# The scan's input term: u kept in token order, every eighth column read by TensorE

## Chip, cores and metric

One core of a Trainium2 chip runs the kernel. The metric is the device time in microseconds (us) of one execution. TensorE is called PE in the rows (its weight loads PEld), VectorE DVE, ScalarE ACT, GpSimd POOL and SyncE SP.

## What is computed

A block of a network on 4096 tokens of 256 channels: first a state-space layer, then a mixture-of-experts attention. The part that matters here is the input term `Bu` of the scan.

```python
proj = h @ W_in                       # 4096 x 768
data, gate = proj[..., :384], proj[..., 384:]
conv = sum(xp[:, j:j + seq, :] * conv_w[:, j] for j in range(3))
u = silu(conv)                        # conv * sigmoid(conv), 4096 x 384
Bu = einsum('bti,si->tbs', u, Bm)     # 4096 x 16
# state = state @ M + Bu[t], t = 0, 1, ...   (M is 16 x 16)
y = einsum('tbs,is->bti', states, Cm)
out = sigmoid(gate) * y @ W_out
```

After it, for each token, 16 experts' q, k and v projections are weighted and summed, and attention over all 4096 tokens follows.

## The kernel before

The 4096 tokens are worked in 8 blocks of 512. The first stage runs to about 790 us of the profile; the second, attention, takes the rest. The change is in the first stage alone.

**A slot of the first stage.** A slot is one block's expert projections: 64 steps (4 tiles of 128 tokens, 16 experts). In each step TensorE makes six matmuls with a moving operand of 384 columns (line 1793) into one of four PSUM banks, and VectorE adds the bank, weighted, to a sum (L1481, and L1478 for the first expert). TensorE may begin a step when the sum of four steps before is done. Between the steps, at step numbers written out by hand, the kernel puts pieces of the state-space layer of the next two blocks: TensorE's `project` at steps 31 to 36, `h2_transposes` at 40, `logits_piece` at 44 and `input_term` at 49. VectorE has its pieces (norms, convolution, routing) at steps of its own table. The body of a slot is written once and looped over; `ahead` is how many blocks follow it. `input_term` is run in the six slots that have two blocks ahead, so for blocks 2 to 7. Blocks 0 and 1 are made by other code, before and just after the first slot begins.

**The path of u.** The convolution leaves `cv`, 128 partitions (channels) by three groups f of 512 tokens, in token order. `conv_sigmoid` on ScalarE (L802) writes `sg = sigmoid(cv)`. `conv_out` on GpSimd (L637) writes `sg = sg * cv`, which is u, and raises `u_ready`. `input_term` on TensorE (L1610) waits for `u_ready` and makes three float32 matmuls, one for each f, with u as the moving operand of 512 columns, into one PSUM bank. The trace holds two records of a matmul and two of a weight load for each float32 matmul. `bu_store` on ScalarE (L807) copies the 16 rows out, and a DMA carries them to DRAM, from where SyncE's queue reads them back (L465) as 8 groups of 16 states in the partitions, 64 tokens each, for the scan of the next slot (L1100 is its first instruction on VectorE).

**Two orders of the tokens.** The scan takes token 8n+g at position n of group g. Two helpers of views say this. `by_group(a)` views a tensor in token order as (f, g, n); `grouped(a)` views a tensor that is stored in group order, 64 tokens of a group in a row, as (f, g, n).

```python
def by_group(a):
    return a.rearrange("p f (n g) -> p f g n", g=NB)     # NB = 8
def grouped(a):
    return a.rearrange("p f (g n) -> p f g n", g=NB)
```

In blocks 2 to 7 ScalarE and GpSimd read `cv` at every eighth float and write `sg` in group order. In blocks 0 and 1 `sg` is in token order: `first_sigmoid` (L907) and `first_u` (L1377) work on one f at a time, and `first_input_term` (L1590) makes 24 matmuls a block, each of which reads 64 columns at every eighth float:

```python
ins = nc.tensor.matmul(ps[:, bank, 0:GT], b_wide[:, B_AT[f] - S * g:B_AT[f] - S * g + P],
                       sg[:, f, g:BT:NB], ...)           # GT = 64
```

**Behind them in the queues.** GpSimd's order around `conv_out` is `row_norms` (its last instruction is L649), `conv_out` (L637), `residual` (L628, L632). ScalarE's is `x_parts` (L827, L832), `conv_sigmoid` (L802), `exp` (L836), `bu_store` (L807). No other code reads `sg`.

Of the kernel before, what the change touches and what calls it, by code (L numbers as in the profile page):

```python
# [7 lines left out]
ALU = mybir.AluOpType  # L8
ACT = mybir.ActivationFunctionType
# [3 lines left out]
def adaln_block_kernel(nc, x, ln_w, ln_b, w_in, conv_w, a_mat, a_mat_t, bm_t, cm_t, w_out,  # L13
# [6 lines left out]
    P = 128  # L20
# [4 lines left out]
    S = a_mat.shape[0]  # L25
# [4 lines left out]
    NB = N // BT  # L30
# [22 lines left out]
    def upto(i, p, per, k=0):  # L53

        return i * (2 * per) + (p * per + k)
# [5 lines left out]
    def wait(eng, sem, value):  # L61

        if not isinstance(value, int) or value > 0:
            eng.wait_ge(sem, value)
# [38 lines left out]
    with ExitStack() as whole:  # L103
# [5 lines left out]
        def sem(name):  # L109
            return whole.enter_context(nc.semaphore(name))  # L110
# [10 lines left out]
        ps = whole.enter_context(nc.psum_tensor("ps", [P, 8, 512], F32))  # L121
# [9 lines left out]
        def carve(shape, at=None):  # L131

            n = 1
            for d in shape:
                n *= d
            start = taken[0] if at is None else at
            taken[0] = max(taken[0], start + n)
            assert taken[0] <= memory.shape[1]
            flat = memory[:, start:start + n]
            if len(shape) == 1:  # L140
                return flat
            if len(shape) == 2:
                return flat.rearrange("p (a b) -> p a b", b=shape[1])
            return flat.rearrange("p (a b c) -> p a b c", b=shape[1], c=shape[2])
# [6 lines left out]
        sg = carve([FI, BT])  # L151
# [8 lines left out]
        cv = carve([FI, BT])  # L160
# [53 lines left out]
        bmt = sb("bmt", [P, (FI - 1) * S + P])  # L214
# [66 lines left out]
        csig_ready = sem("csig_ready")  # L281
        u_ready = sem("u_ready")
# [65 lines left out]
        X0, X1, X2 = 4, 5, 6  # L348
# [52 lines left out]
        def by_group(a):  # L401

            return a.rearrange("p f (n g) -> p f g n", g=NB)

        def grouped(a):

            return a.rearrange("p f (g n) -> p f g n", g=NB)

        def apart(eng):

            eng.sem_inc(carriers, 1)
# [11 lines left out]
        with nc.Block() as block:  # L423
# [155 lines left out]
            def _(pool):  # L579
# [54 lines left out]
                def conv_out(i, p):  # L634

                    pool.wait_ge(csig_ready, upto(i, p, 1, 1) + CONV_MORE)
                    nc.gpsimd.tensor_tensor(grouped(sg), grouped(sg), by_group(cv), ALU.mult).then_inc(u_ready, 1)  # L637

                def row_norms(i, p):

# [40 lines left out]
                def pieces(ahead, c, a, tile):  # L681
                    if ahead >= 2:
                        first_norms(*a)
                    tile(0)
                    if ahead >= 2:
                        low_hidden(*a)
                    second_norm(*c)
                    tile(1)
                    row_norms(*c)
                    if ahead >= 2:  # L690
                        conv_out(*a)
                        residual(*a)
                    tile(2)
                    tile(3)
# [48 lines left out]
            def _(act):  # L743
# [54 lines left out]
                def conv_sigmoid(i, p):  # L798
                    act.wait_ge(conv_ready, upto(i, p, 1, 1) + CONV_MORE)
                    wait(act, bu_mm, upto(i, p, 1, 0))  # L800
                    act.wait_ge(ht_lo_ready, upto(i, p, 1, 1))
                    nc.scalar.activation(grouped(sg), by_group(cv), ACT.Sigmoid).then_inc(csig_ready, 1)  # L802

                def bu_store(i, p):
                    act.wait_ge(bu_mm, upto(i, p, 1, 1))
# [83 lines left out]
                for n in range(3):  # L889
                    rows = slice(n * CM_ROW, n * CM_ROW + S)  # L890
                    ins = nc.scalar.copy(cm_parts[rows, :], cm_ld[rows, :])
# [42 lines left out]
                def pieces(ahead, c, a, high, store, first):  # L934

                    if first:
                        high(0)
                    if ahead >= 2:
                        hidden(*a)
                    if not first:  # L940
                        high(0)
                    store(0)
                    if ahead >= 2:
                        data_out(*a)
                    if first:
                        high(1)
                    if ahead >= 2:
                        gates_out(*a)
                    if not first:
                        high(1)  # L950
                    row_squares(*c)
                    store(1)
                    x_parts(*c)
                    if ahead >= 2:
                        conv_sigmoid(*a)
                    exp(*c)
                    if ahead >= 2:
                        bu_store(*a)
                    high(2)
                    store(2)  # L960
                    high(3)
                    store(3)
# [559 lines left out]
            def _(pe):  # L1522
# [3 lines left out]
                for bank, cols in ((X0, slice(C, 2 * C)), (SHIFT_BANK, slice(0, C))):  # L1526
                    for k in range(KC):
                        ins = nc.tensor.matmul(ps[:, bank, cols], c_bc[:, k, :], wmod_ld[:, k, cols],
                                               start=(k == 0), stop=(k == KC - 1))
                    ins.then_inc(mod_mm, 1)  # L1530
                for n in (1, 2):
                    pe.wait_ge(wmod_in[n], 16)
                    for k in range(KC):
                        ins = nc.tensor.matmul(ps[:, X0 + n, :], c_bc[:, k, :], wmod_ld[:, k, n * BT:(n + 1) * BT],
                                               start=(k == 0), stop=(k == KC - 1))
# [68 lines left out]
                def input_term(i, p):  # L1604

                    pe.wait_ge(u_ready, upto(i, p, 1, 1) + CONV_MORE)
                    pe.wait_ge(proj_evac, upto(i, p, 2 * FI, 2 * FI))
                    pe.wait_ge(h2t_ready, upto(i, p, 1, 0))
                    for f in range(FI):
                        ins = nc.tensor.matmul(ps[:, X1, :], bmt[:, f * S:f * S + P], sg[:, f, :],  # L1610
                                               start=(f == 0), stop=(f == FI - 1))
                    ins.then_inc(bu_mm, 1)

# [163 lines left out]
                def slot(i, p, ahead):  # L1777
# [5 lines left out]
                    for s in range(STEPS):  # L1783
# [36 lines left out]
                        if ahead >= 2:  # L1820
                            if r == PE_TRANSPOSE_N2:
                                n2_transposes(*a)
                            if PE_PROJECT <= r < PE_PROJECT + 2 * FI:
                                project(r - PE_PROJECT, *a)
                            if r == PE_BU:
                                input_term(*a)
# [63 lines left out]
        MAX_AT, n = {}, 0  # L1890
# [543 lines left out]
```

## Time and profile before

| what | value |
|---|---|
| median of 3 runs | 1401.0 us (1400.87 to 1403.66) |
| the profiled execution | 1400.98 us |
| its span, first to last instruction | 1399.0 us |
| mean granted clock of TensorE, of full speed | 0.998 |
| TensorE busy with matmuls | 1361.3 us, 97% of the span |
| VectorE busy | 1153.9 us, 82% |
| GpSimd busy | 725.8 us, 52% |
| ScalarE busy | 685.4 us, 49% |

Busy shares are over the whole span. The profiled execution lies 0.02 us under the median, and 2.0 us of its time are outside the span.

### The profile page before, as it was taken

How to read it: one execution, taken by the hardware profiler on the slowest of the kernel's cores; microseconds unless marked ns; L12 is line 12 of the kernel's file. 1: busy time of each engine (PE TensorE's matmuls, PEld its weight loads, DVE VectorE, ACT ScalarE, POOL GpSimd, SP SyncE). 2: the span in 40 equal slices, each digit the busy share in tenths (PEclk: the TensorE clock that was granted, in tenths of full speed). 3: DMA queues.
4: the chain of work that ended last, by engine and by line, in shares of the span. 5: the costliest groups of instructions: out<-in, count | busy, mean ns of one | idle time of the engine just before them, and what ended most of it. 6: DMA issues, size and time to landing. Idle time of an engine off the chain costs nothing. (4 is left out here: it accounts for less than half of the span.)

```text
span 1399.0 us, 21090 instructions
## 1 busy us (share of the span) xinstructions
PE 1361.3 (97%) x6974; PEld 1204.5 (86%) x6974; DVE 1153.9 (82%) x2176; ACT 685.4 (49%) x1350; POOL 725.8 (52%) x641
## 2 busy tenths in 40 slices
PE   7989999999999999999999899999999999999997
PEld 5889999999999999999999777878787878788776
DVE  7886886868868778585778898989898989999866
ACT  4702314013121040320101598888888888888983
POOL 1551412214113140140123477888888888888897
PEclk9999999999999999999999999999999999999999
DMA  8201110111111101001147500000001010010000
GB/s 230 82 16 32 40 28 28 40 32 29 28 38 29 33 23 43 30 26 28 57 144 230 206 2 19 12 31 16 31 16 31 9 39 8 16 31 16 15 9 31
DMA packets 83389, 63.01 MB, mean 45 GB/s; under 512 B 14240, under 2 KB 76112, under 8 KB 83024
## 3 DMA queue, kind: packets, MB, share of 16 engines
q1 hardware_dynamic: 55136, 46.00, 10.5%
q10 hardware_dynamic: 28144, 15.67, 3.8%
q8 instruction: 55, 0.90, 0.3%
q14 instruction: 54, 0.44, 0.1%
HBM read 36.55 MB, written 25.03 MB: 44 GB/s over the span
## 5 line engine op out<-in xcount | busy, mean ns | idle before, releaser
L1793 PE MATMUL ps<-w_hi,memory_r 128*128 128x384 f32 x2048 | 561.2, 341 | 2.3 <-POOL w_lo L728 1.8
L1481 DVE SCALAR_TENSOR_TENSOR wst<-ps,w_cur,wst 128x384 f32<-128x384 f32 x480 | 295.2, 615 | 150.8 <-PE ps L1793 134.3
L2014 POOL TENSOR_TENSOR memory_rest<-memory_rest,pf 128x512 f32<-128x512 f32 x248 | 346.6, 1398 | 65.9 <-ACT pf L2121 57.2
L1793 PEld LDWEIGHTS ps<-w_hi,memory_r 128*128 128x128 f32 x2048 | 373.8, 188 | 6.9 <-issue 4.1
L1793 PE MATMUL ps<-w_lo,memory_r 128*128 128x384 f32 x1024 | 343.4, 335 | 0.0
L2187 DVE TENSOR_TENSOR p_lo<-pf,p_hi 128x512 fp32r<-128x512 f32 x256 | 281.8, 1101 | 33.1 <-ACT p_hi L2123 32.1
L1793 PEld LDWEIGHTS ps<-w_lo,memory_r 128*128 128x128 f32 x1024 | 192.6, 188 | 4.7 <-issue 1.4
L2121 ACT ACTIVATE pf<-ps 128x512 f32<-128x512 f32 x256 | 153.1, 598 | 72.3 <-PE ps L2293 54.3
L2081 ACT COPY ps<-shift_rows 128x512 f32<-128x512 f32 x254 | 151.7, 597 | 5.8
L2123 ACT ACTIVATE p_hi<-ps 128x512 fp32r<-128x512 f32 x256 | 152.0, 594 | 0.0
L2168 DVE TENSOR_REDUCE mx<-ps 128x1 f32<-128x512 f32 x224 | 147.7, 679 | 1.2 <-PE ps L2282 1.2
L667 POOL TENSOR_TENSOR wst<-wst 128x128 fp32r<-128x128 f32 x28 | 12.9, 461 | 239.8 <-ACT wst L845 239.8
L2204 DVE SCALAR_TENSOR_TENSOR memory_rest<-ps,w_out_s,memory_rest 128x256 f32<-128x256 f32 x252 | 120.7, 479 | 8.2 <-PE ps L2360 3.2
L1994 POOL TENSOR_TENSOR memory_rest<-memory_rest,act_half 128x256 f32<-128x256 f32 x112 | 108.1, 965 | 6.2 <-ACT act_half L2096 1.3
L2317 PE MATMUL ps<-p_hi,memory_kv 128*128 128x512 f32 x256 | 100.9, 394 | 7.4 <-DVE p_lo L2187 7.4
L2291 PE MATMUL ps<-memory_r 128*128 128x512 f32 x256 | 101.9, 398 | 5.5 <-ACT ps L2081 4.1
L842 ACT CAST wst<-ps 128x256 fp32r<-128x256 f32 x28 | 10.5, 373 | 194.5 <-PE ps L1699 194.1
L2360 PE MATMUL ps<-o_hi,ot_hi 128*128 128x512 f32 x256 | 100.0, 391 | 1.4 <-DVE ot_lo L2209 1.4
L2292 PE MATMUL ps<-memory_kv,memory_r 128*128 128x512 f32 x256 | 100.3, 392 | 0.0
L2293 PE MATMUL ps<-memory_r,memory_kv 128*128 128x512 f32 x256 | 100.3, 392 | 0.0
L2319 PE MATMUL ps<-p_lo,memory_kv 128*128 128x512 f32 x256 | 100.0, 391 | 0.0
L2318 PE MATMUL ps<-p_hi,v_lo 128*128 128x512 f32 x256 | 99.8, 390 | 0.0
(256 smaller groups left out, 2198.6 us busy)
## 6 DMA issues: line engine op xcount, KB each, us to landing
qk_scratch<-wst ACTq DMA_DIRECT2D x56, 128.0 KB, 2.2
x_scratch<-memory SPq DMA_DIRECT2D x8, 512.0 KB, 2.9
o_scratch<-memory_rest SPq DMA_DIRECT2D x16, 256.0 KB, 3.2
x2b<-x_scratch SPq DMA_DIRECT2D x32, 128.0 KB, 2.2
out_x<-memory_rest SPq DMA_DIRECT2D x32, 128.0 KB, 1.7
v_scratch<-wst ACTq DMA_DIRECT2D x60, 64.0 KB, 1.8
memory<-in_x SPq DMA_DIRECT2D x7, 512.0 KB, 4.1
memory_r<-qk_scratch SPq DMA_DIRECT2D x9, 256.0 KB, 4.4
```

Of the source, the lines that this page charges most:

```text
L1481: nc.vector.scalar_tensor_tensor(out=dst, in0=src, scalar=w, in1=dst, op0=ALU.mult, op1=ALU.add).then_inc(moe_acc, 1)
L1793: ins = nc.tensor.matmul(ps[:, s % MOE_BANKS, 0:H3], x_part[p][:, k, rows], w_part[:, k, e].rearrange("p t h -> p (t h)"), start=(k == 0 a ...
L1994: nc.gpsimd.tensor_tensor(total, total, halves[n], ALU.add).then_inc(act_summed, 1)
L2014: nc.gpsimd.tensor_tensor(p_sum[:, p], p_sum[:, p], pf[:, j % PB], ALU.add).then_inc(p_summed, 1)
L2081: nc.scalar.copy(ps[:, S_BANK + j % 2, :], shift_rows[:]).then_inc(seeded, 1)
L2121: nc.scalar.activation(pf[:, buf], ps[:, S_BANK + j % 2, :], ACT.Exp, scale=SCALE).then_inc(pf_ready, 1)
L2123: nc.scalar.activation(p_hi[:, buf], ps[:, S_BANK + j % 2, :], ACT.Exp, scale=SCALE).then_inc(p_hi_ready, 1)
L2168: nc.vector.tensor_reduce(mx[:, t, g:g + 1], ps[:, MAX_BANKS[j % 2], :], AX_X, ALU.max).then_inc(max_red, 1)
L2187: nc.vector.tensor_tensor(p_lo[:, j % PB], pf[:, j % PB], p_hi[:, j % PB].bitcast(F32), ALU.subtract).then_inc(p_lo_ready, 1)
L2204: nc.vector.scalar_tensor_tensor(out=y[:, t % 2], in0=src, scalar=w, in1=so_far, op0=ALU.mult, op1=ALU.add).then_inc(y_acc, 1)
L2291: nc.tensor.matmul(dst, k_hi[:, keys], q_hi[:, p], start=shifted, stop=False, skip_group_check=True)
L2317: nc.tensor.matmul(dst, v_hi[:, j], p_hi[:, buf], start=(j == 0), stop=False)
```

## The change

In blocks 2 to 7, u is now kept in token order. ScalarE's sigmoid and GpSimd's product read and write contiguous rows of 1536 floats. TensorE's three matmuls of a block read their moving operand as 8 groups of 64 columns, each at every eighth float. Their number, their weights, their output and all waits stay as they are.

```diff
-        def grouped(a):
-            return a.rearrange("p f (g n) -> p f g n", g=NB)
...
                 def conv_out(i, p):
                     pool.wait_ge(csig_ready, upto(i, p, 1, 1) + CONV_MORE)
-                    nc.gpsimd.tensor_tensor(grouped(sg), grouped(sg), by_group(cv), ALU.mult).then_inc(u_ready, 1)
+                    nc.gpsimd.tensor_tensor(sg, sg, cv, ALU.mult).then_inc(u_ready, 1)
...
                     act.wait_ge(ht_lo_ready, upto(i, p, 1, 1))
-                    nc.scalar.activation(grouped(sg), by_group(cv), ACT.Sigmoid).then_inc(csig_ready, 1)
+                    nc.scalar.activation(sg, cv, ACT.Sigmoid).then_inc(csig_ready, 1)
...
                     for f in range(FI):
-                        ins = nc.tensor.matmul(ps[:, X1, :], bmt[:, f * S:f * S + P], sg[:, f, :],
+                        ins = nc.tensor.matmul(ps[:, X1, :], bmt[:, f * S:f * S + P], by_group(sg)[:, f],
                                                start=(f == 0), stop=(f == FI - 1))
```

## Rows read from the trace of the kernel before

**Rows 1.** Waits from 90 to 620 us: us in total, times, longest us

```profile
DVE wst L1481 <- PE ps L1793: 98.6, 90, 5.6
...
PEld ps L1610 <- issue: 5.7, 24, 0.2
...
POOL memory L637 <- ACT memory L802: 3.7, 6, 0.6
...
PEld ps L1610 <- POOL memory L637: 1.3, 5, 0.3
...
PEld ps L1793 <- DVE wst L1481: 0.8, 1, 0.8
PE ps L1793 <- DVE wst L1481: 0.5, 1, 0.5
```

**Rows 2.** The changed lines by source: duration ns min/median/max, first and last start

```profile
L637 POOL TENSOR_TENSOR memory<-memory x6: 4401/4422/4437, 155.6 to 604.6; 128x1536 f32<-128x1536 f32 x6
...
L802 ACT ACTIVATE memory<-memory x6: 3096/3120/3145, 152.4 to 601.4; 128x1536 f32<-128x1536 f32 x6
...
L1610 PE MATMUL ps<-memory,bmt x36: 591/592/697, 160.7 to 611.4; 128*128 128x512 f32 x36
```

**Rows 3.** Timeline, one block: start us, us, engine, line, idle before

```profile
239.12 3.15 ACT L802 ACTIVATE memory<-memory 128x1536 f32<-128x1536 f32 x1
...
239.32 2.39 POOL L649 TENSOR_TENSOR memory_r<-memory,memory_r 128x1024 fp32r<-128x1024 f32 x1 [1.16 <-ACT memory_r L832]
242.34 4.40 POOL L637 TENSOR_TENSOR memory<-memory 128x1536 f32<-128x1536 f32 x1 [0.63 <-ACT memory L802]
...
246.50 0.34 PE L1793 MATMUL ps<-w_hi,memory_r 128*128 128x384 f32 x1
246.80 2.84 PE L1610 MATMUL ps<-memory,bmt 128*128 128x512 f32 x6
...
246.80 0.30 PEld L1610 LDWEIGHTS ps<-memory,bmt 128*128 128x128 f32 x2 [0.28 <-POOL memory L637]
...
251.90 0.56 ACT L807 COPY bu<-ps 16x512 f32<-16x512 f32 x1
...
254.11 0.34 SPq L465 DMA_DIRECT2D scan_a<-bu_scratch  x1
...
266.13 0.13 DVE L1100 TENSOR_TENSOR scan_a<-scan_a,ps 16x1 f32<-16x1 f32 x1
```

**Rows 4.** Timeline, the first block that runs line 1610

```profile
160.73 2.74 PE L1610 MATMUL ps<-memory,bmt 128*128 128x512 f32 x6
```

**Rows 5.** Timeline of TensorE: 64 columns at every eighth float (L1590), 128 contiguous (L1729)

```profile
33.00 5.84 PE L1590 MATMUL ps<-memory,w_all 128*128 128x64 f32 x48
...
14.62 4.18 PE L1729 MATMUL ps<-ident 128*128 128x128 f32 x36
```

**Rows 6.** The same two lines by source: duration ns min/median/max

```profile
L1590 PE MATMUL ps<-memory,w_all x96: 279/298/302, 33.0 to 80.6; 128*128 128x64 f32 x96
...
L1729 PE MATMUL ps<-ident x94: 273/275/377, 14.6 to 54.1; 128*128 128x128 f32 x94
```

**Rows 7.** Contiguous float32 work of ScalarE and GpSimd, by source

```profile
L748 ACT CAST memory_r<-memory x1: 1472/1472/1472, 8.5 to 8.5; 128x1536 fp32r<-128x1536 f32 x1
...
L907 ACT ACTIVATE memory<-memory x6: 630/652/679, 30.0 to 70.2; 128x512 f32<-128x512 f32 x6
...
L632 POOL TENSOR_TENSOR memory<-memory x7: 2384/2391/2395, 82.2 to 611.5; 128x1024 f32<-128x1024 f32 x7
...
L667 POOL TENSOR_TENSOR wst<-wst x28: 456/462/464, 109.1 to 711.6; 128x128 fp32r<-128x128 f32 x28
```

**Rows 8.** By stretch: busy us of each engine, granted clock, DMA share, GB/s

```profile
33.00:38.80 5.80, 5.80 (x49) 5.63 (x47) 5.23 (x12) 4.04 (x6) 3.40 (x2) 1.00 0.63 179
...
100.00:700.00 600.00, 598.63 (x3387) 569.65 (x3386) 450.08 (x1022) 127.52 (x239) 134.53 (x109) 1.00 0.11 33
840.00:850.00 10.00, 8.38 (x33) 6.33 (x32) 5.92 (x8) 7.14 (x14) 4.07 (x5) 0.83 0.16 53
```

## Prediction

> **What bounds the kernel now.** The change acts in six slots of the first stage, so I read that stage before anything of the whole span. The table by stretch comes first: from 100 to 700 us TensorE is busy 598.6 of 600 us at the full granted clock, VectorE 450, GpSimd 135 and ScalarE 128 [rows 8]. A busy TensorE could still be one that is stretched by waits, so the list of waits comes second. VectorE waits for TensorE's expert matmuls for 98.6 us, and TensorE waits for VectorE's sums for 0.8 and 0.5 us [rows 1]. The reader is to see which way the arrow points: TensorE sets the pace of this stage, VectorE follows it. Whatever the change adds to TensorE's stream is added to the time, and whatever it takes from ScalarE and GpSimd is worth only as much as TensorE waits for them. That is the third thing to read: the weight load of line 1610 is put down five times to GpSimd's product, 1.3 us in all [rows 1].
>
> **What is removed.** Three things get cheaper, one instruction each in six blocks.
>
> ScalarE's sigmoid takes 3.12 us for 1536 elements [rows 2]. It reads every eighth float. A contiguous copy of 1536 takes 1.47 us, and three contiguous sigmoids of 512 take 3 x 0.65 = 1.96 us with three starts in them [rows 7]. So it falls to between 1.47 and 1.96; I take 1.5, as one instruction has one start, and 1.6 us are saved.
>
> GpSimd's product takes 4.42 us [rows 2]. Contiguous products take 2.39 us for 1024 elements and 0.46 for 128, so 2.15 ns for each further element, and 1536 would take 2.39 + 512 x 0.00215 = 3.5 us [rows 7]. The bounds are 3.5 and, if its stride costs it nothing now, 4.4.
>
> What of this reaches TensorE is read from one block [rows 3]. The sigmoid runs from 239.12 to 242.27, the product from 242.34 to 246.74. TensorE's last expert matmul before the term starts at 246.50 and the next should follow 0.17 us later, but line 1610 starts at 246.80, 0.13 late. Its weights could also not be loaded ahead, which shows inside the burst: 2.84 us for six records where the first block, which did not wait, has 2.74 [rows 3, 4]. Together that is 0.23 us. Five blocks have it, so 5 x 0.23 = 1.2 us, which agrees with the 1.3 us of the wait [rows 1]. After the change the sigmoid ends at about 240.6. The product then has to wait only for GpSimd's own line 649, which ends at 241.71 [rows 3]. It ends at 245.3, or at 246.2 if it stays at 4.42 us. Either is before 246.50, so the wait goes whole: **minus 1.2 us**. More can't come of it, as TensorE has nothing else to wait for there. The 2 us and more that the two engines gain beyond this fall into their idle time.
>
> **What is added.** No instruction, no DMA and no wait is added. The three matmuls of a block read their 512 columns at every eighth float, 32 bytes apart, in place of contiguously. In the trace they are six records. Contiguous, one record follows the other after (2.74 - 0.59) / 5 = 0.429 us [rows 2, 4], which is 0.84 ns a column.
>
> The trace of before has the new way of reading too, in the 24 matmuls of 64 columns that blocks 0 and 1 use. 48 of these records take 5.84 us [rows 5]. Without the last one's own 0.298 us [rows 6] that is 5.54 / 47 = 0.118 us from one to the next. Contiguous records of 128 columns, twice as many, follow each other after (4.18 - 0.275) / 35 = 0.112 us [rows 5, 6]. So 64 strided columns take a little longer than 128 contiguous ones. Both bursts are full of weight loads, one for each record, so 0.112 may be the pace of the loads and not of the columns. 64 contiguous columns would need 64 x 0.84 = 54 ns, and be hidden behind a load. If the stride cost nothing, the strided burst would therefore run at 0.112. It runs at 0.118, above the floor that 128 columns hold. The simplest reading is that the columns themselves now set the pace: 118 / 64 = 1.84 ns a column, 2.2 times the contiguous 0.84.
>
> This is an upper bound by the row itself, since 0.118 also holds the weight load. The lower bound is nothing, if the 6 ns above the floor are something else. Which end is nearer, ScalarE's rows tell: its strided read costs 3.12 us for 1536 elements, 2.03 ns each, against 1.47 us contiguous [rows 2, 7], 2.1 times. Two engines with the same ratio over the same memory speak for the upper end. I take eight times the strided record of 64, as the changed matmul reads just eight such groups: 8 x 0.118 = 0.943 us a record.
>
> The sum: 36 records x (0.943 - 0.429) = **plus 18.5 us**. With the 1.2 us gained, plus 17.3 us. The profiled execution took 1400.98 us and the median is 1401.0, so nothing is to be corrected between them: 1401.0 + 17.3 = **1418.3 us**, 1.2% slower.
>
> The sentences on the notes can be left out. The Trainium skill, in "SBUF — State Buffer", section "Door 1: The DMA port swizzle (why `[64,N]` ≈ `[32,N]`)", says that reads lose full bandwidth unless at least two fall on the same 16-byte line; here each falls on its own, and the 0.118 against 0.112 us agrees, though it can't show how much by itself. [...]
>
> **What is late next.** The burst grows by 3.1 us and TensorE passes that on to each later step. ScalarE's copy of the result starts at 251.90 now; the burst would end near 246.67 + 6 x 0.943 = 252.3, so the copy starts near 252.6, 0.7 later. The DMA back starts 2.2 us after the copy now and its first user is at 266.13, which itself moves by 3 us [rows 3]. Nothing new waits. VectorE, two steps behind at this place, catches up and then waits for TensorE.
>
> **Rivals.**
> *The stride is free for TensorE.* Then only the wait goes: 1401.0 - 1.2 = 1399.8 us, not slower. For it: the trace shows the float32 strided records only under weight loads. Against it: 0.118 against 0.112. It decides as long as a record stays under 0.429 + (2.8 + 1.2) / 36 = 0.54 us. Chance 0.08. In a sentence by itself: the Trainium skill, "TensorE: Matmul & The Clock Gate", section "Step-by-step: what each phase is for", says that throughput depends on the number of columns alone, one a cycle; by that rule the record stays at 0.429 us and this rival is the result.
> *A fixed price for each record.* The 6 ns above the floor are a start of each group of 64 and no rate: 36 x 8 x 0.006 = 1.7 us, less 1.2: 1401.5 us. Chance 0.02.
> *VectorE becomes the bound after the burst and hides it.* This needs TensorE to stop for a bank soon after; it would give about 1401. It stops for 1.3 us in 530 us [rows 1], so 0.03.
> *The clock falls.* In the longer burst the array gets columns at under half the rate. If the clock were lowered each time as it is near 840 us, where 10 us at 0.83 cost 1.7 us [rows 8], it would add 6 x 1.7 = 10.2 us: 1428.5 us. Against it: the strided burst at 33 us lasted 5.8 us at a granted clock of 1.00 [rows 8]. Chance 0.03.
>
> **The numbers.** The forecast has 0.83. Its own range: if a strided column costs just twice, 36 x 0.429 - 1.2 = 14.2 us, 1415.2; if it costs ScalarE's 2.03 ns, 512 x 2.03 = 1.04 us a record and 36 x 0.61 - 1.2 = 20.8 us, 1421.8. A lowered clock of 1.7 us, as the one near 840 us, may be lost or come once more as all later work is moved. That gives 1413 to 1423 and leaves out the rivals, which hold 0.16. Slower by over 0.2% (2.8 us, about what can be told from no change) 0.86, within it 0.12, faster 0.02.
>
> **What would show it.** The records of line 1610 follow each other after 0.94 us, a burst near 5.8 us. Lines 802 and 637 take 1.5 and 3.5 us. The wait of line 1610 for GpSimd is gone, and TensorE's waits for VectorE stay near 1 us. The second stage is as long as before. Records at 0.43 us would make the prediction wrong, at once and whole; so would records near 0.94 with an unchanged span.

## Result, and the profile after

| | before | after |
|---|---|---|
| median | 1401.03 us (4 runs) | 1418.81 us (4 runs, 1417.79 to 1420.61) |
| span of the profiled execution | 1399.0 us | 1417.8 us |

The ratio is 1.0121, with a 95% interval of 1.0109 to 1.0133. That is 17.0 us slower (15.3 to 18.6); 17.3 had been forecast. The two medians themselves lie 17.8 us apart, within the same interval. All ratios here leave out slow executions, of which there was one: 1520.53 us at a granted clock of 0.849, among the four of e7 below.

The changed lines, by source (duration ns min/median/max, first and last start), answer to [rows 2]. Line 637 is now L633, 802 is L798 and 1610 is L1606:

```profile
L633 POOL TENSOR_TENSOR memory<-memory x6: 2910/2928/2936, 156.3 to 619.2; 128x1536 f32<-128x1536 f32 x6
...
L798 ACT ACTIVATE memory<-memory x6: 1497/1498/1501, 153.8 to 616.7; 128x1536 f32<-128x1536 f32 x6
...
L1606 PE MATMUL ps<-memory,bmt x36: 1077/1097/1098, 162.1 to 628.9; 128*128 128x512 f32 x36
```

ScalarE's and GpSimd's instructions are shorter, TensorE's are longer. How far apart TensorE's records lie is read from the timeline of one block, the same as in [rows 3]:

```profile
243.47 1.50 ACT L798 ACTIVATE memory<-memory 128x1536 f32<-128x1536 f32 x1
...
245.99 2.93 POOL L633 TENSOR_TENSOR memory<-memory 128x1536 f32<-128x1536 f32 x1
...
250.84 0.34 PE L1789 MATMUL ps<-w_hi,memory_r 128*128 128x384 f32 x1
251.02 5.67 PE L1606 MATMUL ps<-memory,bmt 128*128 128x512 f32 x6
255.63 1.23 PE L1789 MATMUL ps<-w_hi,memory_r 128*128 128x384 f32 x1
...
256.72 0.57 ACT L803 COPY bu<-ps 16x512 f32<-16x512 f32 x1 [1.45 <-PE ps L1606]
```

The product now ends at 248.92, 2.1 us before TensorE needs it, and line 1606 starts 0.18 us after the last expert matmul, as any matmul does there. The burst is 5.67 us long instead of 2.74: (5.67 - 1.10) / 5 = 0.915 us from record to record.

The waits from 90 to 640 us (us in total, times, longest) have more entries than [rows 1], and one has to be read with care:

```profile
DVE wst L1477 <- PE ps L1789: 119.7, 126, 5.6
...
PEld ps L1606 <- issue: 17.0, 24, 0.7
...
ACT bu L803 <- PE ps L1606: 9.5, 6, 2.2
...
PEld ps L1789 <- DVE wst L1474: 3.6, 5, 0.7
...
PE ps L1789 <- DVE wst L1477: 0.5, 1, 0.5
```

The wait for GpSimd's product is gone. VectorE and ScalarE wait longer for TensorE. New is a weight load of the expert matmuls that seems to wait for VectorE, 3.6 us in all. The weight loads of the same block show what it is:

```profile
254.67 0.21 PEld L1606 LDWEIGHTS ps<-memory,bmt 128*128 128x128 f32 x1 [0.71 <-issue]
255.59 0.21 PEld L1789 LDWEIGHTS ps<-w_hi,memory_r 128*128 128x128 f32 x1 [0.71 <-DVE wst L1474]
256.51 0.21 PEld L1789 LDWEIGHTS ps<-w_lo,memory_r 128*128 128x128 f32 x1 [0.71 <-issue]
```

The loads before and behind it wait just as long, 0.71 us, for nothing that is named: each load stands behind a record of 0.92 us. VectorE happened to release a semaphore in that time. The matmul starts at 255.63, in its place in the row of records. So it cost nothing. Two more lists bear this out. Here the expert loads wait 3.6 us by this entry, 6.9 us for nothing named and 1.5 us for L1477, 12.0 in all. In e1 below, with the same strided read, no such entry for the first expert's sum is there, and the loads wait 11.2 us for nothing named and 0.8 for L1481, again 12.0.

**Where the 18.8 us between the two spans lie.** The first start of the changed matmuls is 1.4 us later than before (162.14 against 160.73), and no changed instruction of TensorE has run by then. It comes from the start of the kernel, where eight matmuls on the modulation take longer. The first row is of the kernel before, the second of the changed one:

```profile
11.08 3.70 PE L1534 MATMUL ps<-memory 128*128 128x512 f32 x8 [0.73 <-DMA memory<-in_wmod]
```

```profile
10.89 5.59 PE L1530 MATMUL ps<-memory 128*128 128x512 f32 x8 [0.78 <-DMA memory<-in_wmod]
```

The same is seen in e4 below (5.37 us for seven of them), whose program is the same there, and not in e3 (3.70 us for eight): it comes and goes by execution. What makes it was not looked for. The end of the first stage, four matmuls on the last keys, shows what the six slots cost. Again before, then after:

```profile
781.86 0.66 PE L1721 MATMUL ps<-memory_r 128*128 128x128 f32 x4 [0.35 <-ACT memory_r L869]
```

```profile
799.97 0.66 PE L1717 MATMUL ps<-memory_r 128*128 128x128 f32 x4 [0.35 <-ACT memory_r L865]
```

They are 18.1 us apart. Without the 1.4 us from the start, 16.7 us are the change's. Six bursts longer by 2.93 us make 17.6, and 1.2 us of waits less leave 16.4; the other 0.3 us are not accounted for. The second stage adds 0.7 us, no more than executions of one kernel differ by.

### The profile page after: what moved, and what is told of

The parts are those of the page before. It is cut to its first block and busy times, and to the rows that moved or that the text cites. A ratio compares the mean times of both kernels' runs of the same rounds, so it can differ in the third digit from the quotient of the medians.

```text
span 1417.8 us, 21090 instructions
## 1 busy us (share of the span) xinstructions
PE 1380.2 (97%) x6974; PEld 1207.2 (85%) x6974; DVE 1148.9 (81%) x2176; ACT 676.7 (48%) x1350; POOL 716.7 (51%) x641
## 5 line engine op out<-in xcount | busy, mean ns | idle before, releaser
L1477 DVE SCALAR_TENSOR_TENSOR wst<-ps,w_cur,wst 128x384 f32<-128x384 f32 x480 | 295.4, 615 | 171.2 <-PE ps L1789 157.0
```

Of the source, the lines that this page charges most:

```text
L1477: nc.vector.scalar_tensor_tensor(out=dst, in0=src, scalar=w, in1=dst, op0=ALU.mult, op1=ALU.add).then_inc(moe_acc, 1)
```

## Experiments

Theory A is the prediction's: the time is TensorE's strided reading of the moving operand, and TensorE's stream passes it on whole. The first four kernels part the change into its halves. The next five ask what in the access pattern costs. Two put the same step on another kind of operand.

**e1: TensorE's part alone.** On the kernel before:

```diff
-  nc.tensor.matmul(ps[:, X1, :], bmt[:, f * S:f * S + P], sg[:, f, :],
+  nc.tensor.matmul(ps[:, X1, :], bmt[:, f * S:f * S + P], by_group(sg)[:, f],
```

> Kernel before with one part of the change: TensorE's three matmuls read u at every eighth float; ScalarE and GpSimd still store it in group order. (Line 1610's input is then in another token order, so the scan's input is permuted; the work is the same.) Theory A, the longer time is the strided reading of the moving operand: records 0.918 us apart, 36 x 0.489 = 17.6 us, and the wait of line 1610 for GpSimd (1.2 us in all) stays: 1401.0 + 17.6 = 1418.6 us, ratio 1.0126. Rival B, part of the longer time comes from the earlier ScalarE and GpSimd work colliding with other engines: the time falls clearly below, to 1410 or so.

Measured 1421.04 against 1402.73 us, ratio 1.0128 [1.0114, 1.0142]. The burst, after the wait for GpSimd that stays:

```profile
247.08 4.42 POOL L637 TENSOR_TENSOR memory<-memory 128x1536 f32<-128x1536 f32 x1 [0.61 <-ACT memory L802]
...
251.56 0.30 PEld L1610 LDWEIGHTS ps<-memory,bmt 128*128 128x128 f32 x2 [0.27 <-POOL memory L637]
...
251.56 5.75 PE L1610 MATMUL ps<-memory,bmt 128*128 128x512 f32 x6
```

The whole loss is there with ScalarE's and GpSimd's work untouched, so rival B falls.

**e2: ScalarE's and GpSimd's part alone.** On the changed kernel, TensorE reads `sg[:, f, :]` again; nothing puts the tokens in group order.

> Changed kernel with the strided read taken back: ScalarE's sigmoid and GpSimd's product work on contiguous rows, and TensorE reads u contiguously, in token order, with nothing that puts the tokens in group order (that step of the computation is left out). Theory A: only the wait of line 1610 for GpSimd goes, 5 x 0.23 = 1.2 us: 1399.8 us, ratio 0.9992. Rival: the faster ScalarE and GpSimd are worth more, through VectorE's work that stands beside GpSimd's: 3 us or more, ratio 0.998 or less.

Measured 1401.43 against 1402.73 us, ratio 0.9992 [0.9983, 1.0000]. The burst is 2.74 us long. This half of the change is worth 1.1 us, with an interval that just reaches nothing; the size agrees with the waits read from the rows.

**e3: the reordering moved to ScalarE's copy out of PSUM.** Complete computation, on e2:

```diff
-  nc.scalar.copy(bu[:], ps[0:S, X1, :]).then_inc(bu_ready, 1)
+  nc.scalar.copy(bu[:].rearrange("s (g n) -> s g n", g=NB),
+                 ps[0:S, X1, :].rearrange("s (n g) -> s g n", g=NB)).then_inc(bu_ready, 1)
```

> Complete computation. As e2, and ScalarE's copy of the input term out of PSUM puts the tokens in group order: 16 partitions, read at every eighth float, written contiguously. Theory A: TensorE's records are 0.429 us apart, the copy takes at most 1.3 us instead of 0.56, hidden as its result is first needed 14 us later: 1399.8 us, ratio 0.9992. Rival: the copy in ScalarE's queue delays the q, k, v stores behind it and costs TensorE time: over 1403.

Measured 1401.38 against 1402.73 us, ratio 0.9990 [0.9981, 0.9999]. The burst and the copy:

```profile
246.56 2.74 PE L1607 MATMUL ps<-memory,bmt 128*128 128x512 f32 x6
...
250.71 0.56 ACT L803 COPY bu<-ps 16x512 f32<-16x512 f32 x1
```

The copy takes 0.56 us, as long as the contiguous one in [rows 3]; up to 1.3 us had been allowed for. ScalarE's read of PSUM at every eighth float costs nothing.

**e4: the same, with the step on the writing side.**

```diff
-  nc.scalar.copy(bu[:], ps[0:S, X1, :]).then_inc(bu_ready, 1)
+  nc.scalar.copy(bu[:].rearrange("s (g n) -> s n g", g=NB),
+                 ps[0:S, X1, :].rearrange("s (n g) -> s n g", g=NB)).then_inc(bu_ready, 1)
```

> Complete computation. As e3 with the stride on the writing side: PSUM is read contiguously, and every eighth float of SBUF is written. Same time as e3 by both theories, 1399.8 us; the copy's duration against e3's tells which side is dearer: theory A says the written side costs less than the 2 ns an element that ScalarE's strided read from SBUF cost, as a write waits for nothing; the rival says both cost the same.

Measured 1401.57 against 1402.73 us, ratio 0.9993 [0.9984, 1.0002]: no difference from e3 that can be told. The copy, by source:

```profile
L803 ACT COPY bu<-ps x6: 1060/1063/1075, 165.9 to 614.0; 16x512 f32<-16x512 f32 x6
```

1.06 us for 512 floats is 2.08 ns each, where the strided read from SBUF took 2.03 ns [rows 2]. As the copy is short, its start weighs more in it, so the added time is the better measure: (1.06 - 0.56) / 512 = 0.98 ns a float written with a step, against (3.12 - 1.50) / 1536 = 1.06 ns a float read with one. My expectation of a cheaper write was wrong, or right by very little. On ScalarE it is SBUF's side that costs, read or written; reading PSUM with a step does not.

**e5 to e8: the step alone.** On the changed kernel, with k = 2, 4, 16, 64 in place of 8:

```diff
-  by_group(sg)[:, f],
+  sg.rearrange("p f (n g) -> p f g n", g=k)[:, f],
```

> Changed kernel with TensorE reading u at every second float (8 bytes), 2 groups of 256 columns: the tokens come in another order, the work is the same. Theory A, what counts is how many reads fall on one 16-byte line: two do, so the record stays at 0.429 us and the time is 1399.8 us. Rival B, any step other than one costs: 0.9 us a record, 1417. Rival C, the shape in groups costs, not the step: 2 groups cost a quarter of 8, 0.55 us a record, 1404.

> As e5 with every fourth float (16 bytes), 4 groups of 128 columns. Theory A, one read on each 16-byte line: as slow as every eighth, 0.918 us a record, 1417.5 us. Rival D, a step of up to four floats is free, as a page of the notes puts it: 0.429 us a record, 1399.8 us. Rival C: 4 groups cost half of 8, 0.67 us a record, 1408.

> As e5 with every sixteenth float (64 bytes), 16 groups of 32 columns. Theory A, each read is on a line of its own as at eight: 0.918 us a record, 1417.5 us. Rival C, groups cost: 16 groups, 1.41 us a record, 1434. Rival E, the price grows with the distance: over 1.0 us a record, over 1421.

> As e5 with every sixty-fourth float (256 bytes), 64 groups of 8 columns. Theory A: 0.918 us a record, 1417.5 us, as at eight and sixteen. Rival E, the price grows with the distance or with banks that coincide: clearly above 1.0 us a record. Rival C, groups: above 2 us a record.

One burst of each, in the order 2, 4, 16, 64:

```profile
246.65 2.86 PE L1606 MATMUL ps<-memory,bmt 128*128 128x512 f32 x6
```

```profile
249.45 5.56 PE L1606 MATMUL ps<-memory,bmt 128*128 128x512 f32 x6
```

```profile
250.85 5.31 PE L1606 MATMUL ps<-memory,bmt 128*128 128x512 f32 x6
```

```profile
249.16 5.34 PE L1606 MATMUL ps<-memory,bmt 128*128 128x512 f32 x6
```

With the last record's own duration (0.612, 1.078, 1.036 and 1.040 us) taken off and divided by five:

| floats apart | groups | us a record | ratio to before |
|---|---|---|---|
| 1 (e2) | 1 | 0.429 | 0.9992 [0.9983, 1.0000] |
| 2 (e5) | 2 | 0.450 | 1.0004 [0.9995, 1.0014] |
| 4 (e6) | 4 | 0.896 | 1.0108 [1.0093, 1.0123] |
| 8 (the change) | 8 | 0.915 | 1.0121 [1.0109, 1.0133] |
| 16 (e7) | 16 | 0.855 | 1.0113 [1.0096, 1.0130] |
| 64 (e8) | 64 | 0.860 | 1.0112 [1.0097, 1.0127] |

It is a cliff between two and four floats, and nearly flat behind it: 0.86 to 0.92, and why eight is the dearest stays open. More groups don't cost more (rival C), nor does more distance (rival E). A step of two floats is nearly free, so not every step costs (rival B of e5). A step of four floats is about as dear as one of eight (rival D falls). One expectation was missed here: e5's ratio had been expected at 0.9992, just outside its interval, and came out at 1.0004, 1.7 us more. Of these, 36 x 0.021 = 0.8 us are the records of 0.450 in place of 0.429; the rest is not explained.

The Trainium skill, "SBUF — State Buffer", section "Door 1: The DMA port swizzle (why `[64,N]` ≈ `[32,N]`)", has both halves of what was tested: two reads on a 16-byte line are needed for full bandwidth, and a step of four float32 is free. The runs agree with the first and not with the second, 0.896 against 0.429 us; the measurement decides.

**e11: pairs.** Two neighbouring floats, then eight floats on to the next pair, so every second 16-byte stretch is not read at all:

```diff
-  by_group(sg)[:, f],
+  sg[:, f].rearrange("p (n g two) -> p g n two", g=4, two=2),
```

> Changed kernel with TensorE reading u in pairs: two neighbouring floats, then a step of eight floats to the next pair (4 groups of 64 pairs); the tokens come in another order, the work is the same. Theory A, what counts is that at least two successive reads fall on one 16-byte line: 0.45 us a record as at every second float (e5), 1400.5 us. Rival I, what counts is that lines are skipped (bytes of a line fetched and not used): at eight floats apart half of all lines are skipped, so the record takes clearly more, 0.67 us or above, 1409 or above. Rival J, any pattern that is not a plain step falls back to one float at a time: 0.9 us, 1417.

Measured 1401.39 against 1402.44 us, ratio 0.9997 [0.9988, 1.0007]. The burst:

```profile
247.12 2.91 PE L1606 MATMUL ps<-memory,bmt 128*128 128x512 f32 x6
```

(2.91 - 0.62) / 5 = 0.458 us a record, half of what single floats cost at the same distance. Skipped memory is nearly free (rival I falls), and so is a pattern in three dimensions (rival J falls). What costs is a float read alone, with no other close to it read just before or after. How close is left open: in both cheap runs the two floats of a pair are at most 8 bytes apart and, if the tile begins on a multiple of 16 bytes, on one 16-byte stretch. A step of three floats, or pairs across the border of such a stretch, would tell the two readings apart; neither was run.

**e9: the same step on float32r.** Besides the change, the moving operand of the three matmuls of y:

```diff
-  cm_parts[:, f * P:(f + 1) * P], st_parts[:],
+  cm_parts[:, f * P:(f + 1) * P], st_parts[:].rearrange("p (n g) -> p g n", g=NB),
```

> Changed kernel, and besides the three matmuls of y in each slot (float32r, one record each, 512 columns, 24 in all, 0.231 us apart when contiguous) read the states at every eighth float, so that y comes in another token order. Theory F, a strided float takes a fixed time to fetch and each float32 record uses it twice, so that 1.79 ns a float is the price: the float32r record takes 0.918 us too, 24 x 0.69 = 16.5 us more than the changed kernel, 1435. Rival G, the price is per column that is streamed, 0.90 ns each, and float32 streams its columns twice: 0.459 us, 24 x 0.23 = 5.5 us more, 1424. Rival H, float32r reads in another way that the step does not touch: 0.231 us, 1418.5.

Measured 1424.08 us, ratio 1.0158 [1.0141, 1.0175], which is 0.0037 or 5.2 us above the change's own. The three records of one slot, first of e9 and then of the changed kernel:

```profile
207.43 1.46 PE L1648 MATMUL ps<-st_parts,cm_parts 128*128 128x512 f32 x3
```

```profile
207.80 0.85 PE L1648 MATMUL ps<-st_parts,cm_parts 128*128 128x512 f32 x3
```

With the last record's 0.61 and 0.39 us taken off, they are 0.42 and 0.23 us apart. That is about half of 0.915, rival G, and theory F (0.918 us here too) falls. In both types the step makes a record about 1.8 to 2.1 times as long: 0.42 / 0.23 and 0.915 / 0.429. A float32 record, about twice as long for the same 512 columns, pays 0.49 us, nearer to two and a half times the 0.19 us of float32r than to twice. 24 x 0.19 = 4.7 us, of the 5.2 us measured.

**e10: the same step on weights.** Besides the change, the stationary operand of the output projection, 192 loads:

```diff
-  gy[:, f, t * P:(t + 1) * P], wout[:, f, :],
+  gy.rearrange("p f n -> p (f n)")[:, t * P + f:t * P + f + 1017:8], wout[:, f, :],
```

> Changed kernel, and besides the stationary operand of the 12 matmuls of the output projection in each slot (192 weight loads of 128 columns in all, float32, behind moving operands of 256 columns 0.216 us apart) is read at every eighth float, so that other elements are multiplied. Theory A, a weight load pays for the step as a moving operand does: 128 x 1.79 = 0.23 us a load, just above the 0.216 us of the matmul that hides it, 192 x 0.013 = 2.5 us more than the changed kernel, 1421. Rival, the weight port is slower still with a step or can't be hidden: 0.4 us a load, 35 us more, 1454. Rival, the step is free there: 1418.5.

Measured 1422.86 us, ratio 1.0147 [1.0132, 1.0163], 0.0026 or 3.6 us above the change's own. The two intervals touch (1.0132 and 1.0133), so the records have to bear the reading. One slot's records, first of e10 and then of the changed kernel:

```profile
211.21 5.91 PE L1663 MATMUL ps<-wout,memory 128*128 128x256 f32 x24
```

```profile
211.62 5.34 PE L1663 MATMUL ps<-wout,memory 128*128 128x256 f32 x24
```

The records (0.40 and 0.38 us long themselves) are 0.240 and 0.216 us apart, 192 x 0.024 = 4.6 us. The weight loads' own records grew from 0.190 to 0.335 us. If the loads now set the pace of 0.240 us, a load pays 1.88 ns a weight, about as much as a moving column of a float32 record (0.915 us for 512 is 1.79 ns), and only the part that stands out behind the matmul is seen. The loads' longer records speak for it; that the loads set the pace was not tried by itself. Theory A had 2.5 us here; it was low because it took 1.79 ns a weight, and 1.88 came out.

## Why the prediction was right

**The bound.** TensorE's stream sets the first stage's pace: right. The six bursts grew by 17.6 us and the end of the stage moved by 16.7, with 1.2 us of waits gone.

**ScalarE's sigmoid**, 1.5 us forecast: 1.498. **GpSimd's product**, 3.5 us, and 4.4 as the other bound: 2.93, outside both. The slope was taken from products of 1024 and 128 elements [rows 7], and does not carry over to this one; why 1024 elements take 2.39 us and 1536 take 2.93 wasn't tried. It had no consequence, since the product was early enough in any case.

**The wait of line 1610**, minus 1.2 us: gone from the list of waits, and e2 measured minus 1.1 us (from minus 2.4 to 0).

**The strided record** was the term on which all hung, and its size was somewhat too high: 0.943 us forecast, 0.915 measured, so 36 x 0.486 = 17.5 us instead of 18.5. Eight records of 64 columns stood in for one of 512, and 0.915 / 8 = 0.114 us is 4 ns less than the 0.118 of each. That each of the eight carried a little of its own is likely, but no run shows it; e7 and e8 show even 0.86 us for other steps. With 1.2 us taken off, this gives 16.3 us, and the measured 17.0 (15.3 to 18.6) holds it; that 17.3 was closer than this is chance.

The inference that bore the prediction was that 0.118 against 0.112 us is not a small difference but the top of a large one that is hidden behind weight loads. It held. The floor it was held against was not that of the loads, though: 128 contiguous columns need 128 x 0.84 = 0.107 us by themselves. The trace of before has a burst that shows the loads nearly alone, with 16 moving columns behind each load of 128 weights:

```profile
153.51 1.85 PE L1691 MATMUL ps<-sn,memory 128*128 128x16 f32 x16
```

Without the last one's own 0.26 us its records lie (1.85 - 0.26) / 15 = 0.106 us apart. The strided burst stands 12 ns above this floor, twice as clear as the 6 ns that the prediction had. It was also a near thing. A strided column of up to 0.106 / 64 = 1.66 ns, twice the contiguous 0.84, would have stayed hidden behind the loads, and it costs 1.79 ns. With a price a little lower, the rows of TensorE would have shown nothing, and only ScalarE's ratio would have been left. Records of 64 columns behind loads showed a doubled price as a tenth; 512 columns show it whole.

**What is late next.** ScalarE's copy starts 5.70 us after the burst does, 5.10 before: 0.6 us later. By the forecast's own numbers it was to start 252.6 - 246.67 = 5.9 us after it, 0.8 later. TensorE waited for nothing behind it: its waits for the scan are as before (2.2 us, 7 times, of weight loads).

**The rivals.** A free step is refuted by e1 and by the records themselves. A fixed price per group is refuted by e8: 64 groups cost no more than eight. VectorE did not become the bound: TensorE's matmuls wait for it 0.5 us in all, as before. The sign of about 1 us of waits for VectorE, weight loads included, did not come as it was written: the list has 3.6 + 1.5 + 0.5 = 5.6 us, most of it the entries of weight loads that cost nothing. The granted clock in a burst:

```profile
162.10:167.80 5.70, 5.70 (x9) 1.44 (x8) 4.49 (x13) 0.26 (x1) 2.03 (x1) 1.00 0.00 0
```

It stayed at 1.00, full speed, so that rival falls too.

## What to carry to other kernels

Put a reordering where the engine that bounds the stage doesn't pay for it, and on the PSUM side of an instruction if there is one: in ScalarE's copy out of PSUM it cost nothing (e3), on TensorE's moving operand 2.93 us a block. When the trace holds the new access pattern only under something that hides it, compare it with that cover's own floor, read from a row in which the cover is alone (16 columns behind a load, not 128). Here a pattern that stood a little above the floor had come out from under it, and its price was nearly the whole of its time. A second engine that showed the same ratio for the same pattern made the reading safer than one row.

e3 has the lowest ratio of the complete kernels here, 0.1% under the kernel before, with an interval (0.9981 to 0.9999) that barely excludes no change and overlaps with e4's.

## What the hardware showed beyond that

- In SBUF, what costs is a float read alone. Reads that come in pairs, at most 8 bytes apart, are nearly free (0.450 and 0.458 us a record against 0.429), whether the pairs lie close or eight floats apart; single floats at 4, 8, 16 or 64 floats apart all cost 0.86 to 0.92.
- The price is paid by moving operands in float32 and float32r, by weight loads (0.335 against 0.190 us), by ScalarE's reads (3.12 against 1.50 us for 1536 floats), by its writes (1.06 against 0.56 us for 512) and by GpSimd's product with one of its two inputs at that step (4.42 against 2.93 us for 1536). ScalarE's reads of PSUM at a step of eight floats don't pay it (0.56 us).
